# First FFN: a gelu ahead of a split, row halves from whole rows, splits one step sooner; third queries rotated first; two value groups plain

### Which function is being tuned?

```python
x = x + tanh(g_xattn[0]) * (0.6 * sigmoid(si + sj + b) + 0.4 * layernorm(x))      # from the context
h = layernorm(x)                                                                  # first FFN
dense = rms(gelu(rms(h) @ w_gate) * (rms(h) @ w_up) @ w_down)                     # 256 -> 1024 -> 256
aff = top-2 of softmax((rms(h) * router_scale / 16) @ router_w), renormalised, times per_expert_scale   # 8 experts
moe = rms(sum_e aff[e] * (gelu(rms(h) @ we_gate[e]) * (rms(h) @ we_up[e]) @ we_down[e]))    # 256 -> 128 -> 256 each
x = x + tanh(g_ffn[0]) * rms(dense + moe)
x = x + tanh(g_xattn[1]) * causal_attention(layernorm(x), ctx_512)                # 16 heads of 16
h = layernorm(x)
o = causal_attention(rope(rms(h) @ Wq), rope(rms(h) @ Wk), rms(h) @ Wv) @ Wo      # 32 heads of 128, 4 key/value groups
y = h + o
x = x + tanh(g_ffn[1]) * (y + moe_top8_of_32(rms(y)) + shared(rms(y)))            # silu, 256 -> 128 -> 256 each
```

### What was edited?

In the first FFN the chunks moe0_0 to moe0_3 get their high halves beside steps 3 to 6, before steps 4 to 7, and so their low halves a step sooner as well. The second half of dense1 is split after the first gelu. The halves `xt_a` of the rows are made from `xt_whole`, one copy and one subtraction per tile of rows, where they were made from PSUM with the gain; the transposes of the other rows come after both matmuls of the first product. The router's weights are summed by accumulation, two memsets and the scaling of `rows` move to other steps, and the low half of the last cross queries (`queries_lo(OWN)`) goes ahead of the last `hid_lo`. In the self attention the queries q2 are rotated ahead of the keys k1. The first two groups of values (`PLAIN_VALUES = 2`, eight heads, which all use the first key/value head) are multiplied plain: `v_plain` and `prob_plain` lie where the high halves lay, and no low halves are made of them. The diff, with less context:

```diff
@@ -61,6 +61,7 @@
 PLAIN_OUT = 3
+PLAIN_VALUES = 2
 WHOLE = [CHUNK[k] for k in ("dense0", "dense3", "moe1_2", "moe1_4", "moe1_7", "moe1_11")] + \
@@ -85,7 +86,7 @@
 KEY_HEADS = ((0,), (1,), (2, 3))
-ROPE = ["q0", "q1", "k0", "k1", "q2", "q3", "k2"] + [f"q{_i}" for _i in range(4, NQ)]
+ROPE = ["q0", "q1", "k0", "q2", "k1", "q3", "k2"] + [f"q{_i}" for _i in range(4, NQ)]
 ROPE_BANK = {"k0": 0, "k1": 4, "k2": 5, **{f"q{_i}": 6 for _i in range(NQ)}}
@@ -99,7 +100,7 @@
     LO.append((_sem, 1 + sum(sem == _sem for sem, _ in LO)))
-F0_SPLITS = {2: "dense2", 4: "moe0_0", 5: "moe0_1", 6: "moe0_2", 7: "moe0_3", 8: "xkv",
+F0_SPLITS = {2: "dense2", 3: "moe0_0", 4: "moe0_1", 5: "moe0_2", 6: "moe0_3", 8: "xkv",
              9: "xq", 10: "xo"}
@@ -241,8 +242,12 @@
         o_plain = [cr_plain.take(QUAD, P) for _ in range(2)]
-        k_t, v_r = cr.pair(G, S), cr.pair(T, G * HD)
+        k_t = cr.pair(G, S)
+        v_plain = work[:, cr.at:cr.at + T * G * HD].rearrange("p (t c) -> p t c", t=T)
+        v_r = cr.pair(T, G * HD)
         q_t, o_t = ([cr.pair(QUAD, P) for _ in range(2)] for _ in range(2))
+        prob_plain = [work[:, cr.at + 2 * i * T * QUAD * P:cr.at + (2 * i + 1) * T * QUAD * P]
+                      .rearrange("p (t h c) -> p t h c", t=T, h=QUAD) for i in range(2)]
         prob_t = [cr.pair(T, QUAD, P) for _ in range(2)]
...
@@ -456,10 +461,13 @@
             gained_whole(bank(6), GAIN_PRE1, S, tokens(OWN))
+            def rows_of_dense_hi(t):
+                act.wait_ge(s["xt_whole"], KT if t == OWN else 2 * KT)
+                copy(xt_a[0][:, :, tokens(t)], xt_whole[:, :, tokens(t)], s["xt_hi"])
             split_hi("dense1", (0,))
+            rows_of_dense_hi(OWN)
             act.wait_ge(s["tr_norm"], 2)
             gained_whole(bank(6), GAIN_PRE1, S, tokens(1 - OWN))
-            split_hi("dense1", (1,))
             act.wait_ge(s["rstd_ready"], RSTD_FIRST + 1)
@@ -506,13 +514,13 @@
                 if i == 0:
+                    split_hi("dense1", (1,))
+                    rows_of_dense_hi(1 - OWN)
                     act.wait_ge(s["rstd_ready"], RSTD_FIRST + 2)
-                    gained_hi(xt_a, bank(6), GAIN_PRE1)
                 if i == F0_STEPS - 1:
...
                     act.wait_ge(s["gain_ready"], 1)
-                    act.wait_ge(s["xt_lo"], XT_DENSE)
                     gained_hi(xt_b, bank(6), GAIN_ROUTER)
@@ -605,7 +613,8 @@
                 act.wait_ge(s["v_mm"], i + 1)
-                copy(v_r[0][:, IN_ORDER[i], :], bank(2 + IN_ORDER[i]), s["v_hi"])
+                act.activation(v_plain[:, IN_ORDER[i], 0:HD], bank(2 + IN_ORDER[i], 0, HD), ACT.Copy)
+                copy(v_r[0][:, IN_ORDER[i], HD:], bank(2 + IN_ORDER[i], HD), s["v_hi"])
             v_hi(0)
@@ -621,7 +630,8 @@
                     act.wait_ge(s["pv"], p // 2 - 1)
-                copy(prob_t[p // 2 % 2][0][:, :, 2 * (p % 2):2 * (p % 2) + 2, :],
+                to = prob_plain[p // 2 % 2] if p // 2 < PLAIN_VALUES else prob_t[p // 2 % 2][0]
+                copy(to[:, :, 2 * (p % 2):2 * (p % 2) + 2, :],
                      bank(2 + p % 2).rearrange("p (t e c) -> p t e c", t=T, e=2), s["phi"])
@@ -740,7 +750,7 @@
                                              start=k == 0, stop=k == KT - 1, skip_group_check=True)
-                            if ph == "f0" and i == k == 0:
+                            if ph == "f0" and i == 0 and k == KT - 1:
                                 pe.wait_ge(s["xt_whole"], KT)
@@ -784,8 +794,10 @@
             def rows_of_f0(i):
-                if i in (T, MOE0_FIRST):
-                    pe.wait_ge(s["xt_lo"], XT_MOE0 if i > T else XT_DENSE)
+                if i in (T, T + 1):
+                    pe.wait_ge(s["xt_lo"], XT_DENSE - T + 1 + i - T)
+                if i == MOE0_FIRST:
+                    pe.wait_ge(s["xt_lo"], XT_MOE0)
                 return (xt_b if FFN["f0"][i][4] else xt_a), S
@@ -966,10 +978,12 @@
                 pe.wait_ge(s["pn"], p + 1)
-                if p >= 2:
-                    pe.wait_ge(s["plo"], p - 1)
+                if p < 2:
+                    pe.wait_ge(s["v_lo"], T)
+                elif p - 2 < 2 * PLAIN_VALUES:
+                    pe.wait_ge(s["phi"], p - 1)
                 else:
-                    pe.wait_ge(s["v_lo"], T)
+                    pe.wait_ge(s["plo"], p - 1 - 2 * PLAIN_VALUES)
                 for t in range(T):
@@ -987,7 +1001,10 @@
             def weighted_values(q):
-                pe.wait_ge(s["plo"], 2 * q + 2)
+                if q < PLAIN_VALUES:
+                    pe.wait_ge(s["phi"], 2 * q + 2)
+                else:
+                    pe.wait_ge(s["plo"], 2 * (q - PLAIN_VALUES) + 2)
                 if q == 0:
@@ -997,6 +1014,11 @@
                 for t in range(T):
+                    if q < PLAIN_VALUES:
+                        last = pe.matmul(bank(values_bank(q)), v_plain[:, t, g * HD:(g + 1) * HD],
+                                         prob_plain[q % 2][:, t, :, :].rearrange("p h c -> p (h c)"), start=t == 0,
+                                         stop=t == T - 1, skip_group_check=True)
+                        continue
                     last = product3(bank(values_bank(q)), lambda l: v_r[l][:, t, g * HD:(g + 1) * HD],
@@ -1161,9 +1183,7 @@
             def choice0():
-                step(dve.memset(pad14[:, :, :], SENTINEL))
-                step(dve.memset(topv[:, :, :], SENTINEL))
-                step(dve.tensor_copy(pad14[:, :, 0:E0], logits0))
+                dve.tensor_copy(pad14[:, :, 0:E0], logits0)
                 step(dve.tensor_copy(topv[:, :, 0:TOPK0], top8[:, :, 0:TOPK0]))
@@ -1172,12 +1192,15 @@
                 dve.wait_ge(s["route_e"], 1)
-                step(dve.tensor_tensor(ex0, ex0, sel0, ALU.mult))
-                step(dve.tensor_reduce(st[:, 6, :], ex0, AX.X, ALU.add))
+                for t in range(T):
+                    ins = dve.scalar_tensor_tensor(ex0[:, t, :], ex0[:, t, :], 1.0, sel0[:, t, :], ALU.mult, ALU.mult,
+                                                   accum_out=st[:, 6, t:t + 1])
+                step(ins)
+                dve.tensor_tensor(ex0, ex0, pes.rearrange("p (a e) -> p a e", a=1).to_broadcast([P, T, E0]), ALU.mult)
                 step(dve.reciprocal(st[:, 6, :], st[:, 6, :]))
-                step(dve.tensor_tensor(st[:, 6, :], st[:, 6, :], st[:, 1, :], ALU.mult))
-                step(dve.tensor_tensor(ex0, ex0, pes.rearrange("p (a e) -> p a e", a=1).to_broadcast([P, T, E0]), ALU.mult))
-                dve.tensor_tensor(wexp0[:, :, :], ex0, per_row(st[:, 6, :], T, E0), ALU.mult).then_inc(s["aff_ready"], 1)
+                for t in range(T):
+                    ins = dve.tensor_scalar(wexp0[:, t, :], ex0[:, t, :], st[:, 6, t:t + 1], st[:, 1, t:t + 1], ALU.mult, ALU.mult)
+                ins.then_inc(s["aff_ready"], 1)
             score1, biased1, chosen1 = (bank(6, i * E1, (i + 1) * E1) for i in range(1, 4))
@@ -1195,6 +1218,12 @@
                     .then_inc(s["aff_ready"], 1)
+            def queries_lo(t):
+                await_rstd()
+                dve.wait_ge(s["xq_hi"], 1 if t == OWN else T)
+                dve.scalar_tensor_tensor(xq_rows[:, :, 1, :], bank(X_QUERIES[t], 0, H).rearrange("p (h d) -> p h d", h=NHX),
+                                         st[:, 0, t:t + 1], f32(xq_rows[:, :, 0, :]), ALU.mult, ALU.subtract)\
+                    .then_inc(s["xq_lo"], 1)
             def ffn(ph, ahead, weight, extra=None, before=None):
@@ -1228,6 +1257,8 @@
                         extra(i)
+                if ph == "f0":
+                    queries_lo(OWN)
                 hid_lo(len(steps) - 1)
@@ -1263,9 +1294,16 @@
                     .then_inc(s["xkv_lo"], 1)
+            def rows_of_dense_lo(t):
+                dve.wait_ge(s["xt_hi"], 1 if t == OWN else T)
+                dve.tensor_tensor(xt_a[1][:, :, tokens(t)], xt_whole[:, :, tokens(t)], f32(xt_a[0][:, :, tokens(t)]),
+                                  ALU.subtract).then_inc(s["xt_lo"], 1)
             def beside_f0(i):
                 if i == 0:
-                    gained_lo(xt_a, bank(6), GAIN_PRE1, 0)
+                    split_lo("dense1", (1,))
+                    rows_of_dense_lo(1 - OWN)
+                    dve.memset(pad14[:, :, :], SENTINEL)
+                    step(dve.memset(topv[:, :, :], SENTINEL))
                 if i == 1:
@@ -1274,8 +1312,7 @@
                     split_lo("dense2", (0, 1))
-                if i == MOE0_FIRST - 2:
-                    dve.wait_ge(s["consts_loaded"], 16)
+                if i == MOE0_FIRST + 2:
                     step(dve.tensor_scalar(rows[:, 2, :], rows[:, 2, :], tgate[:, 2:3], None, ALU.mult))
@@ -1287,6 +1324,7 @@
                 if i == MOE0_FIRST - 2:
+                    dve.wait_ge(s["consts_loaded"], 16)
                     weights0()
@@ -1309,15 +1347,10 @@
                 return wexp0[:, t, column:column + 1]
-            split_lo("dense1", (0, 1))
+            rows_of_dense_lo(OWN)
```

(23 more changed lines are left out.)

### What does the profiler show before the change?

One profiled execution on the slowest core, in us unless ns is written; L12 is line 12 of the kernel. 1 busy time (PEld: TensorE's weight loads), 2 busy tenths in 40 slices (PEclk: granted clock), 3 DMA queues, 4 the chain that ended last, 5 costly groups with the idle time before them and its releaser, 6 DMA issues.

```text
span 221.6 us, 3774 instructions; the slowest of 8 cores (220.7 to 221.6 us)
## 1 busy us (share of the span) xinstructions
PE 200.2 (90%) x1192; PEld 160.7 (73%) x1192; DVE 167.1 (75%) x487; ACT 147.9 (67%) x362; POOL 81.6 (37%) x68
## 2 busy tenths in 40 slices
PE   0798998799989999999988888989899999999994
PEld 0445875578767889977777677877788766877783
DVE  1886899946849556778697998689579579797953
ACT  3376696665849998652366685977787496869630
POOL 6210140662111995029319574398771100000000
PEclk9999999999999999999999999999999999999999
DMA  4999999200689220002009912516012599930000
GB/s 88 252 274 340 325 341 328 107 0 0 210 254 305 98 88 3 0 0 95 3 5 257 324 57 85 191 37 224 38 19 123 198 317 317 335 118 0 1 3 24
DMA packets 8996, 32.04 MB, mean 145 GB/s; under 512 B 2320, under 2 KB 2832, under 8 KB 8976
## 3 DMA queue, kind: packets, MB, share of 16 engines
q1 hardware_dynamic: 8976, 31.79, 44.7%
HBM read 31.66 MB, written 0.13 MB: 143 GB/s over the span
## 4 chain that ended last, share of the span: by engine, by line
PE 52%; DVE 26%; ACT 9%; issue 6%; POOL 3%; DMA 2%; SPq 1%; DVEq 0%; ACTq 0%
PE banks L678 27%; DVE w_raw_r L1107 7%; PE banks L899 4%; PE banks L682 3%; PE banks L741 3%; PE banks L882 3%; DVE work L1353 2%; PE banks L769 2%; PE banks L761 2%; PE banks L683 2%; DVE work L1429 2%; DMA x<-in_x 2%; ACT w_hi L428 2%; PE banks L975 2%; DVE work L1427 2%
## 5 line engine op out<-in xcount | busy, mean ns | idle before, releaser
L352 POOL TENSOR_TENSOR w_raw_r<-w_raw,w_hi 128x1024 fp32r<-128x1024 f32 (+2 forms) x18 | 37.8, 2114 | 15.6 <-ACT w_hi L428 15.6
L428 ACT ACTIVATE w_hi<-w_raw 128x768 fp32r<-128x768 f32 (+3 forms) x48 | 40.3, 877 | 0.0
L1107 DVE TENSOR_TENSOR w_raw_r<-w_raw,w_hi 128x768 fp32r<-128x768 f32 (+1 forms) x30 | 31.7, 1090 | 2.3 <-ACT w_hi L428 1.9
L492 ACT ACTIVATE silu_out<-banks,st 128x256 f32<-128x256 f32 (+1 forms) x33 | 15.6, 471 | 21.8 <-PE banks L678 17.3
L417 ACT ACTIVATE work_r<-banks 128x512 fp32r<-128x512 f32 x35 | 20.4, 595 | 13.5 <-PE banks L975 5.7
L678 PE MATMUL banks<-work_r 128*128 128x256 f32 (+1 forms) x144 | 27.8, 332 | 1.6 <-issue 0.6
L1353 DVE CUSTOM_DVE_ANT_0 work<-banks,tables 128x256 f32<-128x256 f32 (+1 forms) x64 | 21.9, 384 | 8.0 <-PE banks L683 4.4
L678 PEld LDWEIGHTS banks<-work_r 128*128 128x128 f32 x144 | 21.4, 189 | 5.2 <-issue 1.3
L345 POOL TENSOR_TENSOR st<-st,neg_half 128x1 f32<-128x1 f32 x16 | 8.8, 554 | 43.2 <-DVE st L1069 43.2
L618 ACT ACTIVATE work<-work 128x256 f32<-128x256 f32 x32 | 15.9, 500 | 7.1 <-DVE work L1353 7.0
L1216 DVE SCALAR_TENSOR_TENSOR hidden<-silu_out,wexp,banks 128x128 f32<-128x128 f32 x48 | 14.4, 342 | 8.1 <-ACT silu_out L492 6.5
(11 more groups left out here) (220 smaller groups left out, 532.9 us busy)
## 6 DMA issues: line engine op xcount, KB each, us to landing
w_raw<-in_weights SPq DMA_DIRECT2D x18, 768.0 KB, 7.7
w_raw<-in_weights SPq DMA_DIRECT2D x20, 512.0 KB, 7.4
work<-in_weights SPq DMA_DIRECT2D x6, 768.0 KB, 12.3
w_raw<-in_weights SPq DMA_DIRECT2D x2, 384.0 KB, 15.9
tables<-in_tables SPq DMA_DIRECT2D x1, 576.0 KB, 17.4
on_all<-in_on_all SPq DMA_DIRECT2D x1, 404.0 KB, 16.2
x<-in_x SPq DMA_DIRECT2D x1, 256.0 KB, 4.7
work<-in_ctx SPq DMA_DIRECT2D x1, 128.0 KB, 2.2
```

The costliest lines, as they stand in the source:

```text
L352: ins = pool.tensor_tensor(part(j, 1)[:, c], raw_chunk(j)[:, c], f32(part(j, 0))[:, c], ALU.subtract)
L428: ins = act.activation(part(j, 0)[:, c], raw_chunk(j)[:, c], ACT.Copy)
L492: act.activation(silu_out[:, i % 2, 0:ne, :], bank(i % 2, 0, ne * P).rearrange("p (e c) -> p e c", e=ne), func, scale=row_scale(t)).then_i ...
L1107: ins = dve.tensor_tensor(part(j, 1)[:, c], raw_chunk(j)[:, c], f32(part(j, 0))[:, c], ALU.subtract)
```

### What were the times without the change?

| what | us |
|---|---|
| time, median of 3 runs (lowest, highest) | 223.55 (223.45, 223.81) |
| the profiled execution's own time | 223.34 |
| its span on the slowest core (all cores) | 221.6 (220.7 to 221.6) |
| TensorE busy | 200.2 (90%) |
| VectorE busy | 167.1 (75%) |
| ScalarE busy | 147.9 (67%) |
| GpSimd busy | 81.6 (37%) |

### What was predicted before the run?

TensorE, busy 200.2 of 221.6 us, was taken to bound the kernel, with its waits winnable. 1.9 + 0.3 + 0.9 + 0.1 = 3.2 us, nine tenths surviving: 223.55 - 2.9 = 220.65 us, between 218.9 and 222.6.

### Did it help?

The kernel now needs 1.8% less time.

| what | before | after |
|---|---|---|
| time, median (lowest, highest), us | 223.50 (223.32, 223.81) | 219.59 (219.23, 219.77) |
| ratio to before, 95% interval | | 0.9823 (0.9811, 0.9834) |
| profiled spans of the cores, us | 220.7 to 221.6 | 216.2 to 217.7 |
| TensorE busy | 200.2 (90%) | 200.3 (92%) |
| VectorE busy | 167.1 (75%) | 162.4 (75%) |

The kernel is 3.9 us faster. The times in this document leave out one execution of 230.46 us, of the experiment that puts the four splits back, in which two cores had a lower clock. TensorE does the same work and waits less.

A forecast was written before the change was run, and what follows sets the result against it.

The forecast's parts named there:

- VectorE limits the first FFN: First FFN, 34 to 46 us: TensorE waits 2.3 us for VectorE's low halves; separating the last chunk from GpSimd's work returns 1.64 us.
- 1.9 us from the FFN's main part: First FFN: 1.9 us won by earlier splits and by moving small routing steps and row scaling.
- The delayed hidden products: First FFN: the split put between 24 and 31 us delays them, giving TensorE new waits of perhaps 0.5 us.
- About 1 us of small routing steps and row scaling: First FFN, 34 to 46 us: the change takes about 1 us of these out of VectorE's stretch.
- 0.3 us from the gelu ahead of the split and the row halves: First FFN: 0.3 us won from the gelu ahead of dense1's second half and row halves made from whole rows.
- Plain values free 2.4 us of VectorE: Self attention, 110 to 132 us: two plain groups save VectorE 2.4 us; if 1.6 us less waiting follows, 0.9 us stays.
- the cost: Self attention: plain products cost TensorE 0.33 us a group, 0.66 us in all.
- 0.1 us for the rotation of the third queries ahead of the second keys: Self attention: this reordering moves work of the same size and was given 0.1 us.
- Nine tenths survive to the end: Whole kernel: nine tenths of the 3.2 us should survive, as TensorE is almost never idle from 46 to 99 us.
- The way to the slower side: FFN gain lost to delayed hidden products, GpSimd pacing attention, only 0.66 us of plain products left: 224.2 us; slower 0.08.
- GpSimd pace the attention: Self attention, part of the slower case: GpSimd, not VectorE, sets the pace, leaving only the 0.66 us of plain products.

### Why was the prediction right, and which of its terms were off?

The main cause of the 3.9 us: VectorE, which paces two stretches of the kernel, is relieved in both. In the first FFN it no longer makes the low halves of the last expert chunk while GpSimd makes low halves of its own, a collision that stretched 1.8 us of work to 3.4 us (1.7 us won). In the self attention it makes no low halves for the first two value groups (1.4 us won). Smaller shares are 0.6 us in the rest of the first FFN, most of it where the scaling of `rows` (0.39 us) no longer stands in VectorE's way; 0.6 us from one instruction moved ahead at the start of the cross attention; and 0.3 us in the self attention and just ahead of it. That makes 4.5 us on a core with the full clock and hardly a wait for loads; the slowest core, which is what is timed, kept 3.9.

Step by step, as the prediction had it:

- **VectorE limits the first FFN, and the last chunk's low halves take 3.38 us only because GpSimd works beside them (1.64 us to win).** Right. With that chunk alone put back to its old step, its low halves took 3.45 us and the kernel 220.88 us, as much as with all four chunks put back (220.96 us). With the chunk put back and GpSimd held until VectorE was through, they took 1.81 us and the kernel 219.72 us, and from the third gelu to the eleventh the stage was as short as in the changed kernel (22.10 and 22.07 us, against 23.73 with the collision).
- **1.9 us from the FFN's main part, after 0.5 us of new waits.** The stage, from the first gelu to the end of the first FFN, won 2.34 us in all. With the four splits alone put back the stage took 43.91 us, where it takes 44.54 before and 42.20 after: the splits carry 1.7 us and the rest of the stage's changes 0.6 us. The prediction did not say how its 1.9 is added up; 2.3 us of waits less 0.5 make 1.8. The delayed hidden products did appear as a wait, 0.7 us where 0.5 us had been before, so the new wait is 0.2 us and not 0.5.
- **About 1 us of small routing steps and row scaling leaves VectorE's stretch from 34 to 46 us.** The place was misread. Before the change they stood between 25.9 and 33.9 us on core 0, and the scaling now stands at 41.5 us, inside that stretch, where VectorE has room. The scaling moved away (0.39 us) and the shorter routing weights (0.12 us) fit the 0.52 us won between the seventh gelu and the ninth. The choice of experts, 0.4 us shorter, won nothing that shows: from the third gelu to the seventh it is 11.5 us with and without.
- **0.3 us from the gelu ahead of the split and the row halves.** Not found: from the first gelu to the third the kernel went from 4.05 to 3.97 us on core 0, in which TensorE now waits 0.6 us for `xt_whole`. The first gelu itself stands at 16.4 us in both on that core; over the cores it lies between 15.67 and 16.88 us, so that 0.2 us won ahead of it could not be seen.
- **Plain values free 2.4 us of VectorE, of which 1.6 us become less waiting, and cost TensorE 0.66 us.** The mechanism is right and the size too small. From the first masked maxima to those of slot 8, VectorE works 24.38 us without the plain groups and 21.84 with them, so 2.5 us are freed. TensorE stands 4.1 us (26.56 - 22.42) without and 2.7 us (25.21 - 22.53) with them: 1.5 us less waiting, about as forecast. The term that was off is the cost. One group was priced rightly: on the chain the second takes 1.72 us plain and 1.39 split, 0.33 us more. But the value products together grew from 3.4 to 3.8 us, 0.4 in place of 0.66, and TensorE's busy time in the stretch by 0.11 us (22.42 to 22.53). Where the rest of the price went stays open.
- **0.1 us for the rotation of the third queries ahead of the second keys.** At most 0.2 us: what the attention kept when the plain groups were taken out. No run changed the order alone.
- **Nothing was counted for the low halves of the cross queries.** That was the term that was missing: put back behind the FFN's last low halves, they made the stage from the FFN's end to the first rotation of queries 0.57 us longer (38.24 to 38.81), in which TensorE waited for them.
- **Nine tenths survive to the end.** On one core all of it survived: from slot 8 to the end the two kernels take 83.8 us on core 0. The slowest core kept 3.9 of the 4.5 us, close to nine tenths, but for reasons that the prediction did not name, so that this share is luck. One is the clock: three cores of the profiled run lost 1.0 us to a fall of it, and in all four executions the slowest core had a mean clock of 0.991 or 0.992 and took 0.4 to 0.9 us more than the slowest of the cores without a fall. The other is loads: some cores waited up to 2.4 us for one in the FFN, and with the 576 KB of the rotation's tables loaded behind the expert chunks no core's stage was longer for it, and the kernel took 218.76 us.

The sum of 3.2 us stands against 4.5 us on core 0, and the forecast of 2.9 us against 3.9. The self attention was too small by 0.6, the start of the cross attention by 0.6 and the FFN's main part by 0.4, and the start was too large by 0.2; 0.1 us just ahead of the self attention was not counted. The way to the slower side, in which VectorE's hidden products give back all of the FFN's gain, did not happen: the new wait for them was 0.2 us. Nor did GpSimd pace the attention: up to slot 8 TensorE waited 0.2 us for its normalisation in both kernels, though it now waits 0.6 us there for low halves of weights that GpSimd makes.

### What carries over to other kernels?

Before an engine's work is moved to an earlier place, compare the duration of its slowest instance with its usual one: where the same instruction takes 2.59 us in place of 0.95, look at what the other engine does in that time, and separate the two, even with a wait that makes one of them start later. When a bottleneck engine gets its work earlier, look at once at what feeds it, on every core and not only on the slowest: here the loads came up to 2.4 us too late on some cores. Moving one unrelated load behind them took nearly all of these waits away, and the kernel was 0.6 us faster, part of which may be the clock. And look for single instructions that stand in the order of a busy engine ahead of what the matrix engine waits for: one such exchange was worth 0.6 us, and one scaling moved to a quiet place 0.4, while shorter routing steps brought 0.1.

### What did the runs show of the hardware?

VectorE and GpSimd subtractions with both inputs in SBUF exclude each other: VectorE's took 2.59 us in place of 0.95, GpSimd's 2.35 in place of 1.84, and a VectorE scaling of 128x256 from SBUF to SBUF took 1.63 in place of 0.34, up to 0.15 us after the end of GpSimd's instruction. VectorE instructions with one input in PSUM went at their usual pace beside GpSimd (`hidden`, 0.59 us a pair beside it and 0.60 without).

The clock of TensorE fell in the changed kernel where it had not before. On core 5 (length, PE, PEld, DVE, ACT, POOL busy, clock, DMA share, GB/s):

```profile
115.00:116.00 1.00, 0.29 (x3) 0.04 (x1) 0.47 (x1) 0.97 (x3) 1.00 (x2) 1.00 1.16 377
116.00:117.00 1.00, 0.73 (x6) 0.73 (x6) 1.00 (x6) 0.07 (x1) 1.00 (x2) 1.00 1.24 287
117.00:118.00 1.00, 0.69 (x7) 0.45 (x5) 1.00 (x3) 1.00 (x5) 1.00 (x1) 1.00 0.66 180
118.00:119.00 1.00, 0.69 (x2) 0.63 (x3) 1.00 (x7) 1.00 (x3) 0.98 (x2) 0.72 1.03 267
119.00:120.00 1.00, 1.00 (x3) 0.75 (x3) 0.97 (x2) 1.00 (x4) 1.00 (x2) 0.50 0.76 263
...
121.00:122.00 1.00, 1.00 (x7) 1.00 (x6) 1.00 (x1) 0.02 (x1) 0.00 (x0) 0.57 1.02 427
122.00:123.00 1.00, 1.00 (x11) 1.00 (x10) 0.67 (x3) 0.58 (x1) 0.63 (x1) 1.00 0.37 154
```

From about 118.4 to 121.9 us, by these means of one microsecond each, the granted clock was 0.50, that is 1.2 GHz of 2.4, after TensorE had been busy 0.29 of 115 to 116 us and about 0.7 of each of the next two; its longest standstill there was 0.98 us. It cost 1.0 us: from the fifth to the ninth slot's maxima cores 1, 4 and 5 took 15.75 us and the other five cores 14.78. Cores with as little work in those microseconds kept the full clock: core 3 was busy 0.26, 1.00 and 0.39 us of the three and kept it, core 4 with 0.29, 1.00 and 0.38 did not. So what decides it stays open. Mean clocks of 0.991 or 0.992 came on 9 of 32 core spans of the changed kernel and on none of the 128 of the kernel before that ran beside the experiments. So a part of a gain can be lost to the clock on some cores, in some runs.
